# Second norm and root norm by tokens, gate sums in the router's product, states cleared behind the scaled keys

### What is the reference?

```python
h = layernorm(xn) * ln1_g + ln1_b             # over the 128 features of a token
h = h * rsqrt(mean(h * h) + 1e-6) * rms_in_w  # root norm
q, k, v, gate = h @ Wq, h @ Wk, h @ Wv, h @ Wg        # 128, 128, 256, 256 columns
a, b = h @ Wa, h @ Wb                                 # 4 + 4 columns: the gate sums
g, beta = -exp(A_log) * softplus(a + dt_bias), sigmoid(b)
probs = softmax(xn @ router_w.T)                      # 16 columns, the 4 largest are kept
...
S = S * exp(g_t); S = S + k_t (v_t - k_t S) beta_t    # per head, states start from zero
```

### What was edited?

- The second norm's gain and shift and the root norm are now applied with tokens on partitions. VectorE makes `h` from `xn` by eight operations (`scaled_h`, chunk 5) and one addition (`shifted_h`, chunk 6) against rows of gain and shift that are spread over the partitions once, at the start. ScalarE takes the mean squares of the eight tiles (`mean_squares`, chunk 6), GpSimd makes the root `rho` (`roots`, chunk 7), and ScalarE scales the tiles with it (`root_norm`, chunk 7). They are transposed (`hnT`) where the `rms` sums stood, and copied out. `xsT`, the squares by features, the `rms` matmuls, their logarithm and exponential and the product `hn` are gone.
- `normalise` moves from chunk 5 to chunk 4 on ScalarE, and a table preload from the inside of chunk 3 to its head.
- The 8 gate-sum columns are multiplied in one product with the router's 16 (24 columns, right side `xnT`); VectorE scales them by token (`zscale`) and adds `zshift`, both made by GpSimd.
- `hn` has two buffers, one of which also holds the decay sums (`mcum`) of the other group.
- The states are cleared behind `scale` instead of behind the values' transposes, with a new wait on the values at the first chunk.

`roots` waits on the mean squares; at the start rows of gain and shift are made by two matmuls from diagonal matrices, and the gate-sum weights are scaled by the gain. The diff without declarations, bank lists and these starts:

```diff
--- before.py
+++ after.py
...
             def sums(p):
                 if p + 2 < groups:
-                    pool.wait_ge(hn_ready.sem, hn_ready.at(p + 2, 1))
+                    pool.wait_ge(*copied(p + 2, "hnT", 1))
                 pool.wait_ge(y_evac.sem, y_evac.at(p, 2))
                 pool.wait_ge(*copied(p, "enc", 1))
                 pool.wait_ge(*copied(p, "enc", 0))
                 pool.tensor_tensor(xres_[p % 3][:], x2, xres_[p % 3][:], ALU.add).then_inc(xx2_ready.sem, 1)
+            def roots(g):
...
+                rsqrt_into(rho[:, :], hms[:, :], rtmp[:, :], K_EPS, link).then_inc(rho_ready.sem, 1)
+                pool.wait_ge(rho_ready.sem, rho_ready.at(g, 1))
+                pool.tensor_tensor(zscale[:], rs2[:], rho[:], ALU.mult)
+                link(pool.tensor_tensor(zshift[:], bc_mid(b_ab[:, :], TILES), bc_last(rho[:, :], 2 * H), ALU.mult))
+                pool.tensor_tensor(zshift[:], zshift[:], bc_mid(rowb[:, 0:2 * H], TILES), ALU.add) \
+                    .then_inc(zscale_ready.sem, 1)
...
                         norm_scales(after)
+                    if after is not None and c == 7:
+                        roots(after)
                 if p is not None:
...
-            def normalise_again(g):
-                act.wait_ge(xn_ready.sem, xn_ready.at(g, 1))
+            def mean_squares(g):
+                act.wait_ge(h_ready.sem, h_ready.at(g, 1))
                 for t in range(TILES):
-                    ins = act.activation(xs[:, t, :], xn_[g % 3][:, t, :], ACT.Copy, scale=rs2[:, t:t + 1])
-                ins.then_inc(xs_ready.sem, 1)
-            def features(g):
+                    ins = act.activation(hn_[g % 2][:, t * P:(t + 1) * P], hx[:, t, :], ACT.Square, scale=P ** -0.5,
+                                         accum_out=hms[:, t:t + 1])
+                ins.then_inc(hms_ready.sem, 1)
+            def root_norm(g):
+                act.wait_ge(rho_ready.sem, rho_ready.at(g, 1))
+                for t in range(TILES):
+                    ins = act.activation(hx[:, t, :], hx[:, t, :], ACT.Copy, scale=rho[:, t:t + 1])
+                ins.then_inc(hx_ready.sem, 1)
+            def features(g, name, dst):
                 for hf in range(2):
-                    act.wait_ge(*full_of(g, "xnT", hf))
-                    act.activation(half(xnT_[g % 2], hf), bank(g, "xnT", hf), ACT.Copy) \
-                        .then_inc(emptied(g, "xnT", hf), 1)
-                for hf in range(2):
-                    act.wait_ge(*full_of(g, "xsT", hf))
-                    act.activation(half(hT, hf), bank(g, "xsT", hf), ACT.Identity,
-                                   scale=vecs[:, V_LN1G:V_LN1G + 1], bias=vecs[:, V_LN1B:V_LN1B + 1]) \
-                        .then_inc(emptied(g, "xsT", hf), 1)
-            def feature_squares(g):
-                for hf in range(2):
-                    act.wait_ge(*copied(g, "xsT", hf))
-                for hf in range(2):
-                    act.activation(half(xin_flat, hf), half(hT, hf), ACT.Square).then_inc(hsq_ready.sem, 1)
-            def rms(g):
+                    act.wait_ge(*full_of(g, name, hf))
+                    act.activation(half(dst, hf), bank(g, name, hf), ACT.Copy).then_inc(emptied(g, name, hf), 1)
+            def small_exps(g, link):
                 act.preload_act_table_set("natural_log_exp_and_others")
-                if g:
-                    act.wait_ge(inv_ready.sem, inv_ready.at(g - 1, 1))
-                for hf in range(2):
-                    act.wait_ge(*full_of(g, "rms", hf))
-                    act.activation(half(rl[:, 0, :], hf), bank(g, "rms", hf), ACT.Ln, bias=k_(K_EPS)) \
-                        .then_inc(emptied(g, "rms", hf), 1)
-                act.wait_ge(*copied(g, "rms", 0))
-                act.wait_ge(*copied(g, "rms", 1))
-                act.activation(rl[:, 0, :], rl[:, 0, :], ACT.Exp, scale=-0.5).then_inc(rms_ready.sem, 1)
-            def small_exps(g, link):
-                act.preload_act_table_set("natural_log_exp_and_others")
-                act.wait_ge(*copied(g, "router"))
-                act.activation(er[:], lsh[:], ACT.Exp).then_inc(er_ready.sem, 1)
-                act.wait_ge(*copied(g, "ab"))
+                act.wait_ge(er_shifted.sem, er_shifted.at(g, 1))
+                act.activation(er[:], er[:], ACT.Exp).then_inc(er_ready.sem, 1)
+                act.wait_ge(zab_ready.sem, zab_ready.at(g, 1))
                 link(act.activation(zabs[:], zab[:], ACT.Abs))
...
                 if c == 3 and g is not None:
-                    act.preload_act_table_set("natural_log_exp_and_others")
                     exp_of(g, "decay", decay)
...
                     exp_of(g, "fromstart", fromst)
-                if c == 5 and after is not None:
+                if c == 4 and after is not None:
                     normalise(after)
                 if c == 6 and after is not None:
-                    normalise_again(after)
+                    mean_squares(after)
+                if c == 7 and after is not None:
+                    root_norm(after)
...
                 for c in range(NC_SEQ):
+                    if g is not None and c == 3:
+                        act.preload_act_table_set("natural_log_exp_and_others")
                     if p is not None:
...
                 if after is not None:
-                    features(after)
+                    features(after, "xnT", xnT_[after % 2])
                 gelu(r, 16)
-                if after is not None:
-                    feature_squares(after)
                 gelu(r, 17)
                 if g is not None:
                     merge(g)
                 if after is not None:
-                    rms(after)
+                    features(after, "hnT", hn_[after % 2])
                 if g is not None:
...
-                    logits = bank(g, "router")[:, 0:TILES * E].rearrange("p (t e) -> p t e", e=E)
+                    both = bank(g, "router")[:, 0:TILES * (E + 2 * H)].rearrange("p (t n) -> p t n", n=E + 2 * H)
+                    logits = both[:, :, 0:E]
                     dve.wait_ge(*full_of(g, "router"))
                     link(dve.tensor_reduce(lmax[:], logits, AX.X, ALU.max))
-                    dve.tensor_tensor(lsh[:], logits, bc_last(lmax[:, :], E), ALU.subtract) \
+                    dve.tensor_tensor(er[:], logits, bc_last(lmax[:, :], E), ALU.subtract) \
+                        .then_inc(er_shifted.sem, 1)
+                    dve.wait_ge(zscale_ready.sem, zscale_ready.at(g, 1))
+                    dve.tensor_tensor(zab[:], both[:, :, E:], bc_last(zscale[:, :], 2 * H), ALU.mult) \
                         .then_inc(emptied(g, "router"), 1)
-                    dve.wait_ge(*full_of(g, "ab"))
-                    dve.tensor_tensor(zab[:], bank(g, "ab")[:, 0:TILES * 2 * H].rearrange("p (t n) -> p t n", n=2 * H),
-                                      bc_mid(rowb[:, 0:2 * H], TILES), ALU.add).then_inc(emptied(g, "ab"), 1)
+                    dve.wait_ge(*copied(g, "router"))
+                    dve.tensor_tensor(zab[:], zab[:], zshift[:], ALU.add).then_inc(zab_ready.sem, 1)
                 if c == 1:
                     decay_and_beta(g, link)
                 if c == 2:
                     dve.wait_ge(*full_of(g, "columns"))
                     two = bank(g, "columns")[:, 0:2 * NCH].rearrange("p (k c) -> p k c", k=2)
-                    dve.tensor_tensor(mcum, bc_last(two[:, 0], C), bc_mid(cst[:, C_UPTO:C_UPTO + C], NCH), ALU.mult) \
+                    if g:
+                        dve.wait_ge(*full_of(g - 1, "ogate", 1, 1))
+                    dve.tensor_tensor(mcum(g), bc_last(two[:, 0], C), bc_mid(cst[:, C_UPTO:C_UPTO + C], NCH), ALU.mult) \
                         .then_inc(mcum_ready.sem, 1)
...
                     keys_in_columns(g)
+                if c == 6 and after is not None:
+                    shifted_h(after)
                 if c == 6:
                     invert(g, range(6, 10), link)
                 if c == 7:
                     convolve(g, 2, link)
-            def late(p, g, c, link):
+            def late(p, g, after, c, link):
...
                     turn_pairs(g)
+                if c == 5 and after is not None:
+                    scaled_h(after)
                 if c == 5:
...
-            def new_hn(g):
-                dve.wait_ge(rms_ready.sem, rms_ready.at(g, 1))
-                dve.wait_ge(*copied(g, "xsT", 1))
-                if g:
-                    dve.wait_ge(*full_of(g - 1, "ogate", 1, 1))
-                dve.tensor_tensor(hn[:], hT[:], rl[:, 0, :], ALU.mult).then_inc(hn_ready.sem, 1)
+            def scaled_h(g):
+                dve.wait_ge(xn_ready.sem, xn_ready.at(g, 1))
+                for t in range(TILES):
+                    ins = dve.scalar_tensor_tensor(out=hx[:, t, :], in0=xn_[g % 3][:, t, :], scalar=rs2[:, t:t + 1],
+                                                   in1=g_row, op0=ALU.mult, op1=ALU.mult)
```

(152 more changed lines are left out.)

14 lines of the change are left out of this document (6 added, 8 removed).

### What did one profiled run look like?

How to read it: one execution, slowest core, us unless ns; L and a number is a source line. 1 busy time by engine, 2 the same in 40 slices (tenths; PEclk the granted TensorE clock), 3 DMA queues, 4 the chain that set the end, 5 groups by cost and what they waited for, 6 DMA issues and landing times.

```text
span 1003.0 us, 43171 instructions
## 1 busy us (share of the span) xinstructions
PE 867.2 (86%) x19304; PEld 608.3 (61%) x19376; DVE 719.6 (72%) x1811; ACT 602.7 (60%) x1071; POOL 302.4 (30%) x380
## 2 busy tenths in 40 slices
PE   2685898899989999899989999999989999887964
PEld 1353575566666666666666665666666666655752
DVE  1557486778779777878779777878779776875352
ACT  5664576476946586476946587476946587243322
POOL 1040014242334223342334223342334223242141
PEclk9788999999999999999999999999999999978996
DMA  3134031331144021431144021431144021430100
GB/s 107 43 87 116 14 86 47 85 89 34 55 109 120 14 86 41 121 81 35 54 106 123 14 80 40 121 87 34 55 103 125 14 58 41 121 87 13 34 25 21
DMA packets 116937, 68.38 MB, mean 68 GB/s; under 512 B 71952, under 2 KB 97808, under 8 KB 116752
## 3 DMA queue, kind: packets, MB, share of 16 engines
q1 hardware_dynamic: 116752, 65.62, 24.1%
HBM read 52.49 MB, written 13.11 MB: 65 GB/s over the span
## 4 chain that ended last, share of the span: by engine, by line
PE 51%; DVE 20%; ACT 14%; issue 7%; DMA 4%; POOL 1%; SPq 1%; POOLq 0%; ACTq 0%; DVEq 0%
PE ps L1307 19%; PE ps L1326 18%; PE ps L1467 7%; DVE conv L926 3%; DVE raw L1206 3%; DVE raw L1207 3%; ACT raw L828 2%; DMA rl<-scratch_a_dram 2%; PE ps L1526 2%; PE ps L1313 2%; ACT conv L648 2%; DMA scratch_a_dram<-raw 2%; DVE vtok L1123 2%; PE ps L1361 2%; DVE hid L1136 1%
## 5 line engine op out<-in xcount | busy, mean ns | idle before, releaser
L1467 PEld LDWEIGHTS ps<-wdown,hid 128*128 128x128 f32 x1152 | 154.7, 203 | 51.8 <-issue 35.6
L1467 PE MATMUL ps<-wdown,hid 128*128 128x128 f32 x1152 | 165.8, 291 | 8.7 <-DVE hid L1136 8.0
L1307 PE MATMUL ps<-xnT,wup 128*128 128x512 f32 x288 | 161.9, 645 | 9.6 <-ACT raw L838 5.5
L926 DVE SCALAR_TENSOR_TENSOR conv<-raw,vecs,conv 128x1024 f32<-128x1024 f32 x96 | 123.9, 1291 | 14.5 <-ACT conv L648 12.2
L552 POOL TENSOR_TENSOR og<-og,ogate 128x128 f32<-128x128 f32 x128 | 92.1, 741 | 138.4 <-DVE og L1167 128.9
L814 ACT ACTIVATE delta<-ps 128x256 f32<-128x256 f32 x64 | 24.3, 380 | 179.7 <-PE ps L1326 179.7
L522 POOL TENSOR_TENSOR omr<-oms,small 128x4 f32<-128x4 f32 x64 | 24.3, 379 | 349.7 <-DVE oms L1160 349.7
L1307 PE MATMUL ps<-hn,wproj 128*128 128x512 f32 x192 | 103.5, 658 | 6.4 <-DVE hn L1057 3.2
L1136 DVE TENSOR_TENSOR hid<-hid,gates 128x512 f32<-128x512 f32 x128 | 91.2, 719 | 20.5 <-ACT hid L801 19.5
L801 ACT ACTIVATE hid<-ps 128x512 f32<-128x512 f32 x144 | 80.9, 597 | 29.2 <-PE ps L1307 28.9
L523 POOL TENSOR_TENSOR orr<-omr,small 128x4 f32<-128x4 f32 x64 | 74.1, 1158 | 5.0
(11 more groups left out here) (153 smaller groups left out, 1803.8 us busy)
## 6 DMA issues: line engine op xcount, KB each, us to landing
gates<-scratch_gate_dram SPq DMA_DIRECT2D x256, 128.0 KB, 3.1
xin<-in_x_dram SPq DMA_DIRECT2D x8, 512.0 KB, 4.7
xres<-in_x_dram SPq DMA_DIRECT2D x8, 512.0 KB, 4.7
scratch_a_dram<-raw SPq DMA_DIRECT2D x8, 512.0 KB, 2.8
rl<-scratch_a_dram SPq DMA_DIRECT2D x32, 128.0 KB, 3.6
scratch_t_dram<-raw SPq DMA_DIRECT2D x8, 512.0 KB, 2.7
rl<-scratch_t_dram SPq DMA_DIRECT2D x32, 128.0 KB, 3.9
out_dram<-xres SPq DMA_DIRECT2D x8, 512.0 KB, 3.8
```

Of the source, the lines that this page charges most:

```text
L926: ins = dve.scalar_tensor_tensor(out=cv, in0=raw[b4][:, :, i:i + T], scalar=w, in1=cv, op0=ALU.mult, op1=ALU.add)
L1307: pe.matmul(bank(g, *job), lhs, rhs, start=True, stop=True).then_inc(filled(g, *job), 1)
L1467: ins = pe.matmul(ps[:, BANK_Y, t * P:(t + 1) * P], h[:, t * P:(t + 1) * P], wdown[:, m, :], start=(m == 0 and t == 0), stop=(m == BLKS - ...
```

### How long did it take before?

| | |
|---|---|
| time, median of 3 runs | 1008.83 us |
| the profiled execution, time / span | 1004.91 / 1003.0 us |
| TensorE busy | 867.2 us (86%) |
| VectorE busy | 719.6 us (72%) |
| ScalarE busy | 602.7 us (60%) |
| GpSimd busy | 302.4 us (30%) |
| mean granted TensorE clock | 0.948 of full |
| chain that ended last | PE 51%, DVE 20%, ACT 14%, issue 7%, DMA 4% |
| `hn` product, L1057 | 8 x 1216 ns |
| clearing of the states, L1270 | 8 x 272 ns |
| gate-sum matmuls, L1361 | 128 x 262 ns |
| `rms` matmuls (ps<-xin,cst, L1307) | 32 records, 679 ns each |

### What was expected?

The round of about 113 us was taken as set in turn by TensorE, VectorE and the turned inverse. +8.7 - 4.0 = +4.7 us in seven rounds, +33 us at most, was halved to about +17 us: 1026 us, range 1000 to 1043 us.

### Faster or slower?

The kernel now needs 5.6% more time.

The changed kernel takes 1063.55 us (median of 4 runs, 1056.49 to 1069.68) against 1008.03 us; the ratio is 1.0555, 95% interval 1.05 to 1.0609. It is slower by about 55 us, where 1026 us had been forecast. The profiled execution took 1058.1 us, with a span of 1055.8 us.

The account below looks back on a forecast made before the run.

Parts of the forecast that it names:

- VectorE's new work: Inverse's VectorE chain: eight operations of 128 columns, 2.3 us, and an addition of 1024 columns, 1.2 us; +3.5 us a round.
- gains: What goes from the path: `hn` product, clearing of states, separate gate-sum products, TensorE's wait for the logarithm; 4.0 us a round.
- The wait for the root: Last chunk: ScalarE waits for GpSimd's root, delaying GELU, VectorE's product and the turned inverse; +4.2 us a round.
- the last two waits: The delta copy delayed about 1 us by normalising one chunk earlier, and the last chunk's root wait of +4.2 us.
- The full sum: All delays less what goes: +8.7 - 4.0 = +4.7 us in each of seven rounds, +33 us at most.
- the earlier normalising: ScalarE's normalising one chunk earlier should delay a delta copy by about 1 us.
- the gate sums in the router's product: Separate gate-sum products go from TensorE in front of the first chunk's last product; 1.95 us a round won.
- the missing product of `hn`: VectorE's product for the normed features, right before the next round's first residual, goes; 1.22 us a round won.
- the cleared states: Clearing of the states before the next round's first residual goes from that place; about 0.3 us a round won.
- a wait for the logarithm: TensorE's wait for the logarithm goes from the path; about 0.5 us a round won.

### Why the direction was right and the size wrong

The forecast was 1026 us, with 1000 to 1043 us as its range; measured were 1063.55 us.

**Main cause.** ScalarE scales the normed tokens by a root that GpSimd computes late in the last chunk, and does it in front of the expert layer's next GELU. Engines work their lists in order, so VectorE's product of that GELU and, behind it, the turning of the inverse wait too: 3.99 us of idle time of VectorE in a round, and a pause of TensorE of 6.43 us instead of 0.39 us in front of the merges. After this pause TensorE's granted clock stood at 0.50, its lower level of 1.2 GHz, for a part of the merges or all of them, and they took 22.1 us on average instead of 17.3. With the scaling moved behind the last GELU the kernel took 1033.48 us (ratio 1.031 instead of 1.056) and the stretch up to the turned inverse 4.06 us less. With TensorE's remaining pause filled as well it took 1019.37 us (ratio 1.012). The old kernel with nothing but a wait of 3.96 us at this place was slower by a ratio of 1.038 (two executions, 1037.69 and 1049.24 us). By the profiles of the two kernels the difference of 52.8 us is made up of 24.4 us for this wait, 22.4 us for the merges and 23.5 us for VectorE's new work and the rest of its stretch, less 17.0 us of gains and 0.5 us in the first round and the tail.

**The wait for the root was foreseen and then halved.** The forecast worked out that the turned inverse would begin 4.2 us later in each round; 4.06 us were measured. It then took off half of all it had summed up (+4.7 us a round, 33 us), although its reason spoke of the last two waits only: "a good part of the last two waits is absorbed, since all engines shift together". That step failed. A wait is absorbed where the engine that is held up had to wait for something later anyway, and in the old timeline VectorE went from product to turned inverse without a gap: next to nothing of the wait was absorbed. The full sum would have given about 1042 us. As a sum of delays it was close: without the merges the six rounds became 47.9 - 17.0 = 30.9 us longer, where 6 x 4.7 = 28 us had been summed up.

The Trainium skill, PSUM — Partial Sum Buffer, section Engine vs sequencer instructions, says that ScalarE's, VectorE's and GpSimd's queues are strict first in, first out. The trace agrees: the GELU whose input TensorE had finished before 569.66 us began at 574.39 us, behind the eight scalings.

**The clock was not in the sum.** This is the second step that failed: the forecast counted delays only and put TensorE's lower clock at nothing, without a reason. The merges became 29.1 us longer in six rounds, with the same matmuls at a lower clock; 6.7 us of this came back in the last merges, where it happened to be better than before (17.4 us for 24.1). That was luck: with the normalising back in chunk 5 the last merges took 24.8 us. The trace of the old kernel held the warning: in its last round, which lacks the next group's transposes, TensorE paused for 3.20 us before the merges, and these took 24.06 us at a clock of 0.57, against 17.1 to 17.7 us at 1.00 in the rounds with a pause of 0.39 us. That lowering the clock costs time by itself is shown by matmuls without use, set into the pause: nothing was taken away, the clock in the first 2 us of the merges was 1.00 in all six rounds instead of 0.50, and the ratio fell from 1.056 to 1.041. Within one execution of the kernel with the later scaling, whose pauses of 2.34 us are all alike, the merges took 18.2 us in the round at 1.00 and 25.8 to 25.9 us in three rounds at 0.52 or 0.53.

The Trainium skill, TensorE: Matmul & The Clock Gate, section HAM oscillation — how this bites in real kernels, describes the same loss, gaps in TensorE's work after which it goes on at half rate. The trace agrees with the mechanism (0.50 behind pauses of 6.43 us), with exceptions in both directions below.

**VectorE's new work was priced well.** The forecast had 3.5 us a round for the eight scalings and the addition, and about 1 us for the earlier normalising. The scalings took 2.17 us and the addition 1.22 us. With the wait for the root out of the way the stretch up to the turned inverse was 3.9 us longer than before, 4.5 us were forecast.

**The gains were put too high.** Forecast were 4.0 us a round from the gate sums in the router's product, the missing product of `hn`, the cleared states and a wait for the logarithm. The rest of the round became 2.8 us shorter, 17.0 us in six rounds. The last 0.5 us, for the logarithm, would lie in the merges, where the clock hides it; its share was not measured by itself, nor was the clearing of the states.

**The largest new wait meant nothing.** ScalarE waits 42.5 us in all for GpSimd's first root since its normalising stands in chunk 4. With the normalising back in chunk 5 this wait was 2.0 us and the kernel took 1071.78 us, no less than 1063.55.

**What stays open.** With order and pause mended the kernel is still 1.2% above the one before, about 12 us. The added matmuls' own 8 us would explain more than half of it, and in the profile of that kernel the clock still fell inside the merges in four of six rounds (0.77 to 0.86 on average); how the rest divides is not shown. A version with useful work in the pause instead was not tried. Why the clock fell behind some short pauses and not behind others is open too.

### What carries over to other kernels?

Before an operation that waits for another engine goes into an engine's list, look at what stands behind it there: if that feeds the critical chain, the wait is paid in full in every round, and an idle time of the same length elsewhere may cost nothing. Do not discount a wait that has been traced link by link, unless a row shows the slack. When TensorE loses work in front of a dense stretch, or is made to wait there, compare the granted clock of that stretch in rounds with and without such a pause, and price the lower level as a term of its own.

### What did the runs show of the hardware?

- Without added matmuls, in the rounds with all three groups in work, the merges took 17.1 to 18.2 us at a granted clock of 1.00, 19.2 to 20.5 us at 0.75 to 0.77 and 25.6 to 25.9 us at 0.50 to 0.53. They are small matmuls (32x32 blocks with 16 columns), mixed with large ones, and TensorE counts as busy for nearly the whole stretch; yet in one round of the kernel with the late scaling the clock stayed at 0.50 from about 334 to 358 us.
- A pause is not a sure sign: pauses of 2.34 us, equal to within 0.01 us in six rounds, were followed by clocks of 0.57, 0.52, 0.52, 1.00, 0.75 and 0.53. In the last round a pause of 3.20 us was followed by 0.57 in the kernel before and one of 3.22 us by 0.90 in the kernel with the late scaling. All six pauses of 6.43 us, in the changed kernel, were followed by 0.50 in the first 2 us of the merges.
- The time varies with it from run to run: the changed kernel took 1056.49 us at a mean clock of 0.91 and 1069.68 us at 0.882.
- GpSimd's power of 8 columns takes 1.63 to 1.68 us, of 4 columns 1.16 us, its multiplication of 8 columns 0.20 us: a root on GpSimd is long even for a few columns.
- ScalarE's sums over a row come as a second record of 187 ns behind each activation of 294 ns, yet eight pairs took 2.44 us together, no more than eight plain scalings.
